# Folded scores, a softmax head on ScalarE, and a reordered start and end in a cross-attention and feed-forward kernel

## The chip, the cores and the metric

One core of one Trainium2 chip runs the whole kernel. The metric is the device time of one execution in microseconds; the median of three runs is given, and one further execution was recorded by the hardware profiler. PE is TensorE, PEld its weight loads, DVE is VectorE, ACT is ScalarE, POOL is GpSimd, and SP issues nearly all DMAs.

## What is computed

For each of 8 batches of 256 positions by 1024 columns, the reference does this (autocorrelation attention per column, then a feed-forward layer with 16 rank-16 experts, which the kernel folds into one weight matrix):

```
corr = ifft(fft(layernorm(x)) * conj(fft(ctx))).real      # along the 256 positions
w, idx = top_k(corr, 11);  w = softmax(w)
out[pos] = sum_i w[i] * ctx[min(idx[i] + pos, 255)]
x = x + tanh(g_xattn) * out
x = x + tanh(g_ffn) * (layernorm(x) @ W.T + b + sum_e probs[e] * (layernorm(x) @ A[e].T) @ B[e].T)
```

## The kernel before

The work is cut into 16 units, a unit being one batch and 512 of its columns, and 16 row tiles j of 128 rows by 1024 columns for the feed-forward layer. x and ctx lie in memory as pairs of rows (row n and its mirror image), so that a transform of 256 positions becomes two products with 128 by 128 tables of cosines and sines. The whole order is written out by hand, for each engine apart: in each engine's block, first come small functions, one for each step, then the list of calls in the order in which that engine issues them, each with its own waits on semaphores. Nothing else sets the order.

A unit u goes through these steps. **Queries:** ACT takes sums and sums of squares of the rows (`row_sums`, `row_squares`), POOL makes scales of them (`query_scales`), ACT normalizes (`normalize_queries`), POOL adds and subtracts the mirror halves (`fold_queries`), PE transforms them (`query_spectra`). **Values:** POOL folds the context rows (`fold_values`), ACT rounds them and POOL takes the rest (`rest_of_values`), PE transforms them (`even_values`, `odd_values`), ACT copies the result to V. **Scores:** DVE multiplies the spectra (`score_products`, `score_sums`), PE transforms them back (`scores`, L268 and L269, two products of 256 columns for each of 4 tiles), ACT copies the scores to SBUF (`copy_scores`), DVE finds the 11 largest (`first_tops`, `last_tops`). **Softmax:** `top_differences` (DVE), `top_exps` (ACT), `top_sums` (DVE), `top_logs` (ACT), `exp_biases` (DVE), `all_exps` (ACT); `choose` (DVE) keeps the chosen ones. **Outputs:** POOL folds the weights (`fold_weights`), PE turns them (`turn_weights`) and transforms them (`even_weights`, `odd_weights`), DVE multiplies with V (`even_products`, `odd_products`, `product_sums`), PE transforms back (`outputs`), DVE adds to x (`add_outputs`). **Feed-forward of row tile j:** statistics on ACT (`output_sums`, `output_squares`), scales on POOL (`row_scales`), `normalize_rows` on ACT, `turn_rows` on PE, rounding on ACT (`round_rows`), the rest on DVE (`rest_of_rows`), `ffn_rounded` (L316) and `ffn_rest` (L323) on PE, `add_ffn` on DVE, and the store. Among the first units, `prepare_weights` (16 calls on each of PE, DVE, ACT and POOL) adds the experts into W.

In the middle of the program each engine repeats one list for each unit k. On PE it is:

```
even_weights(k); turn_rows(k - 3); even_values(k + 2); odd_weights(k); query_spectra(k + 2)
odd_values(k + 2); ffn_rounded(k - 3); scores(k + 2); outputs(k); turn_weights(k + 1); ffn_rest(k - 3)
```

The PSUM buffer tq_ps is shared by the query spectra, the scores and the turned rows: `turn_rows` and `query_spectra` wait until the scores have been copied out (`c_evac`). SP loads the bias into gbias after the last `prepare_weights` of PE (`after_weights`), since gbias holds half of A until then; ACT waits for it in `normalize_rows(0)`.

Of the kernel before, what the change touches and what calls it, by code (L numbers as in the profile page):

```python
# [21 lines left out]
RING = 4  # L22
# [6 lines left out]
QC, QS, OC, OS, IDENT = range(0, 5 * P, P)  # L29
# [12 lines left out]

def build(nc, x, ctx_kv, v_last, g_attn, g_ffn, W, bias, A, B, probs, table, value_table, inverse, out):
    with ExitStack() as ctx:
# [6 lines left out]
        def whole_and_split(name, shape):  # L52
            with nc.sbuf_tensor(name, shape, F32) as whole:
# [10 lines left out]
        xr = sb("xr", [P, RING, 2, D])  # L64
        qh = sb("qh", [P, 2, HALF])
# [18 lines left out]
        top_rel = sb("top_rel", [P, TILES, TOPK])  # L84
        top_sum, exp_bias = (sb(n, [P, TILES]) for n in ("top_sum", "exp_bias"))
# [1275 lines left out]
```

## Time and profile before

| | us |
|---|---|
| median of 3 runs (542.92 to 544.18) | 543.52 |
| profiled execution, its own time | 543.15 |
| its span (first to last instruction) | 541.3 |
| PE busy | 487.4 (90%) |
| DVE busy | 395.1 (73%) |
| ACT busy | 275.4 (51%) |
| POOL busy | 269.5 (50%) |
| PE in the chain that ended last | 82% of the span |
| DMA, fastest of 40 slices | 411 GB/s |

Busy times are sums over one engine's instructions with overlaps counted once; the chain is followed back from the last instruction, at each step to what released it. The mean granted clock of TensorE was 0.989 of full speed.

### The profile page before, as it was taken

How to read it: one execution, taken by the hardware profiler on the slowest of the kernel's cores; microseconds unless marked ns; L12 is line 12 of the kernel's file. 1: busy time of each engine (PE TensorE's matmuls, PEld its weight loads, DVE VectorE, ACT ScalarE, POOL GpSimd, SP SyncE). 2: the span in 40 equal slices, each digit the busy share in tenths (PEclk: the TensorE clock that was granted, in tenths of full speed). 3: DMA queues.
4: the chain of work that ended last, by engine and by line, in shares of the span. 5: the costliest groups of instructions: out<-in, count | busy, mean ns of one | idle time of the engine just before them, and what ended most of it. 6: DMA issues, size and time to landing. Idle time of an engine off the chain costs nothing.

```text
span 541.3 us, 5702 instructions
## 1 busy us (share of the span) xinstructions
PE 487.4 (90%) x1888; PEld 336.1 (62%) x1888; DVE 395.1 (73%) x723; ACT 275.4 (51%) x413; POOL 269.5 (50%) x229
## 2 busy tenths in 40 slices
PE   0399898787899999999999999999999999976996
PEld 0265464444576767676867676777767678742775
DVE  0149999987978787878889797978896765674210
ACT  3538544675756547645655665744673236320600
POOL 1764848578765646355564737373637134300210
PEclk9999999998999999999999999999999999997999
DMA  7990003006001401040204020312000001000010
GB/s 254 411 351 2 1 0 117 1 1 232 1 0 40 157 38 41 17 178 1 79 1 183 12 78 1 118 77 77 2 39 1 39 0 40 39 39 1 39 40 39
DMA packets 9788, 37.71 MB, mean 70 GB/s; under 512 B 1568, under 2 KB 1568, under 8 KB 8736
## 3 DMA queue, kind: packets, MB, share of 16 engines
q1 hardware_dynamic: 9200, 37.36, 18.7%
q8 instruction: 15, 0.25, 0.2%
q14 instruction: 13, 0.11, 0.1%
q10 hardware_dynamic: 560, 0.00, 0.1%
HBM read 28.97 MB, written 8.39 MB: 69 GB/s over the span
## 4 chain that ended last, share of the span: by engine, by line
PE 82%; DVE 6%; ACT 4%; issue 3%; DMA 2%; POOL 2%; SPq 0%; DVEq 0%; ACTq 0%; POOLq 0%
PE fo_ps L316 22%; PE fo_ps L323 10%; PE vo_ps L295 6%; PE vo_ps L296 5%; PE tq_ps L268 5%; PE tq_ps L269 5%; PE tq_ps L227 5%; PE fo_ps L216 3%; PE xw_ps L288 2%; PE xw_ps L283 2%; PE xw_ps L278 2%; PE tq_ps L303 2%; PE xw_ps L289 2%; DMA prob<-in_value_table 2%; PE xw_ps L284 2%
## 5 line engine op out<-in xcount | busy, mean ns | idle before, releaser
L316 PE MATMUL fo_ps<-w_hi,xT_r 128*128 128x512 f32 x256 | 80.5, 396 | 2.7 <-ACT xT_r L565 2.2
L1179 POOL TENSOR_TENSOR prob<-left 128x512 f32<-128x512 f32 x32 | 40.0, 1271 | 84.0 <-DVE left L866 84.0
L316 PE MATMUL fo_ps<-w_lo_r,xT_r 128*128 128x512 f32 x256 | 79.0, 390 | 0.0
L323 PE MATMUL fo_ps<-w_hi,xT_r 128*128 128x512 f32 x256 | 62.5, 396 | 0.0
L316 PEld LDWEIGHTS fo_ps<-w_hi,xT_r 128*128 128x128 f32 x256 | 47.8, 188 | 14.7 <-ACT xT_r L565 2.7
L1152 POOL TENSOR_TENSOR KV<-vt 128x512 f32<-128x512 f32 x16 | 20.6, 1287 | 69.3 <-PE vo_ps L257 52.5
L316 PEld LDWEIGHTS fo_ps<-w_lo_r,xT_r 128*128 128x128 f32 x256 | 48.0, 188 | 10.1
L323 PEld LDWEIGHTS fo_ps<-w_hi,xT_r 128*128 128x128 f32 x256 | 47.4, 188 | 10.1 <-issue 0.5
L833 DVE MAX8 top<-corr 128x8 f32<-128x256 f32 x64 | 22.5, 413 | 35.0 <-ACT corr L511 34.7
L268 PE MATMUL tq_ps<-inv,QX 128*128 128x256 f32 x128 | 39.2, 388 | 4.3 <-DVE QX L825 4.3
L1162 POOL TENSOR_TENSOR KV_r<-KV,KV_r 128x1024 fp32r<-128x1024 f32 x16 | 38.0, 2373 | 7.7 <-ACT KV_r L491 7.7
L295 PE MATMUL vo_ps<-WX,inv 128*128 128x512 f32 x64 | 34.8, 627 | 7.1 <-DVE WX L891 5.5
L511 ACT ACTIVATE corr<-tq_ps 128x1024 f32<-128x1024 f32 x16 | 16.4, 1022 | 47.8 <-PE tq_ps L269 47.8
L910 DVE TENSOR_TENSOR xr<-xr,fo_ps 128x1024 f32<-128x1024 f32 x16 | 19.4, 1213 | 28.6 <-PE fo_ps L323 28.6
L1168 POOL TENSOR_TENSOR xr<-xr,gbias 128x1024 f32<-128x1024 f32 x16 | 38.0, 2383 | 2.9 <-ACT xhat L558 2.9
L255 PE MATMUL vo_ps<-KV_r,vtab_hi 128*128 128x512 f32 x32 | 18.9, 589 | 22.6 <-POOL KV_r L1162 22.6
L269 PE MATMUL tq_ps<-inv,QX 128*128 128x256 f32 x128 | 39.0, 387 | 0.0
L565 ACT ACTIVATE xT_r<-tq_ps 128x1024 fp32r<-128x1024 f32 x16 | 16.4, 1024 | 42.7 <-PE tq_ps L303 42.7
L534 ACT ACTIVATE WX<-xw_ps,g_t 128x1024 f32<-128x1024 f32 x16 | 17.8, 1113 | 33.4 <-PE xw_ps L278 20.4
L296 PE MATMUL vo_ps<-WX,inv 128*128 128x512 f32 x64 | 33.7, 608 | 0.0
L1143 POOL TENSOR_TENSOR eq<-qh 128x512 f32<-128x512 f32 x16 | 20.5, 1282 | 24.8 <-ACT qh L486 20.6
L527 ACT ACTIVATE prob<-corr,exp_bias 128x256 f32<-128x256 f32 x64 | 27.3, 498 | 9.1 <-DVE exp_bias L860 9.1
(108 smaller groups left out, 1158.5 us busy)
## 6 DMA issues: line engine op xcount, KB each, us to landing
xr<-in_x SPq DMA_DIRECT2D x16, 512.0 KB, 3.9
vt<-in_ctx SPq DMA_DIRECT2D x8, 1024.0 KB, 6.6
out<-xr SPq DMA_DIRECT2D x16, 512.0 KB, 2.6
vl<-in_v_last SPq DMA_DIRECT2D x8, 512.0 KB, 4.4
w_lo<-in_W SPq DMA_DIRECT2D x8, 512.0 KB, 16.0
xr<-in_B SPq DMA_DIRECT2D x1, 1024.0 KB, 12.7
xhat<-in_A SPq DMA_DIRECT2D x1, 512.0 KB, 12.8
gbias<-in_A SPq DMA_DIRECT2D x1, 512.0 KB, 13.9
```

The costliest lines, as they stand in the source:

```text
L227: mm(tq_ps[:, n, :], tab[:, c:c + P], src[:, :], start=True, stop=True).then_inc(q_full, 1)
L268: mm(ps, QX[:, 0, cols], inv[:, SC:SC + L], start=True, stop=False)
L269: last = mm(ps, QX[:, 2, cols], inv[:, SS:SS + L], start=False, stop=True)
L295: mm(vo_ps[:, n, :], inv[:, c0:c0 + P], WX[:, p0, :], start=True, stop=False)
L296: last = mm(vo_ps[:, n, :], inv[:, c1:c1 + P], WX[:, p1, :], start=False, stop=True)
L316: mm(fo_ps[:, q, :], xT_hi[:, k, :], wt[:, k, q * HALF:(q + 1) * HALF], start=(k == 0 and wt is w_hi), stop=False)
L323: last = mm(fo_ps[:, q, :], xT_lo[:, k, :], w_hi[:, k, q * HALF:(q + 1) * HALF], start=False, stop=(k == KD - 1))
L527: nc.scalar.activation(prob[:, t, :], corr[:, t, :], ACT.Exp, bias=exp_bias[:, t:t + 1]).then_inc(exp_done, 1)
L833: nc.vector.max(top[:, t, 0:8], corr[:, t, :]).then_inc(top_step, 1)
L1162: ptt(KV_r[:, 0::2, :], KV[:, 0::2, :], KV_r[:, 1::2, :].bitcast(F32), ALU.subtract).then_inc(kv_lo, 1)
L1168: ptt(x_tile(j // 2, j % 2), x_tile(j // 2, j % 2), gbias[:, :], ALU.add).then_inc(gb_added, 1)
L1179: ptt(prob[:, :, f * P:(f + 1) * P], left[:, :, 0:P], left[:, :, P:L], op).then_inc(fold_step, 1)
```

## The change

**Scores.** `scores` makes two products of 128 columns for each of 4 tiles, cosines into one PSUM bank and sines into the other. `copy_scores` (ACT) copies the first bank only, and `unfold_scores` (DVE, new) makes the two halves of 256 scores as its sum and difference with the second bank. What waited for `c_evac` on PE now waits for `corr_done` of DVE. The queries are therefore mirrored about another point and loaded apart from x, as `xq` (another 1 MB for each batch), into a buffer of their own; the ring of x tiles has 3 places in place of 4. **Softmax head.** `top_softmax` on ACT does what `top_differences`, `top_sums` and `exp_biases` did on DVE and `top_exps` and `top_logs` on ACT. **First unit.** DVE takes from POOL `fold_values(0)`, `fold_values(1)`, `rest_of_values(0)` and `fold_queries(0)`, and from ACT the statistics of one of the two first query tiles. **Early products.** PE runs 13 products of zeros before its first real work. **Last batch.** The statistics of the last batch's rows are made by DVE (`layer_stats`, `last_scales`). **Order.** The lists of all engines are written anew, the first five units and the end above all; PE's repeated list keeps its order.

```
 def scores(u, read, count):
...
-                for t in range(TILES):
-                    cols = slice(t * P, (t + 1) * P)
-                    ps = tq_ps[:, t // 2, t % 2 * L:(t % 2 + 1) * L]
-                    mm(ps, QX[:, 0, cols], inv[:, SC:SC + L], start=True, stop=False)
-                    last = mm(ps, QX[:, 2, cols], inv[:, SS:SS + L], start=False, stop=True)
+                for n, (c, plane) in enumerate(((SC, 0), (SS, 2))):
+                    for t in range(TILES):
+                        cols = slice(t * P, (t + 1) * P)
+                        last = mm(tq_ps[:, n, cols], QX[:, plane, cols], inv[:, c:c + P], start=True, stop=True)
                 last.then_inc(c_full, 1)
...
+            def early_products():
+                pe.wait_ge(consts_ready, 2)
+                for _ in range(EARLY):
+                    mm(fo_ps[:, 0, :], WX[:, 0, 0:P], WX[:, 0, :], start=True, stop=True).then_inc(early_done, 1)
+                pe.wait_ge(early_done, EARLY)
+                pe.wait_ge(ld_tab, 16)
...
+            def top_softmax(u):
+                act.wait_ge(top_step, 16 * u + 12)
+                nc.scalar.activation(minus_top[:, :], top[:, :, 0], ACT.Copy, scale=-1.0).then_inc(minus_done, 1)
+                act.wait_ge(minus_done, u + 1)
+                for t in range(TILES):
+                    nc.scalar.activation(top_rel[:, t, :], top[:, t, 0:TOPK], ACT.Exp, bias=minus_top[:, t:t + 1],
+                                         accum_out=top_sum[:, t:t + 1]).then_inc(top_exp_done, 1)
+                act.wait_ge(top_exp_done, TILES * (u + 1))
+                nc.scalar.activation(top_sum[:, :], top_sum[:, :], ACT.Ln).then_inc(log_done, 1)
+                act.wait_ge(log_done, u + 1)
...
+                for t in range(TILES):
+                    nc.scalar.activation(exp_bias[:, t:t + 1], top_sum[:, t:t + 1], ACT.Identity, scale=-1.0,
+                                         bias=minus_top[:, t:t + 1]).then_inc(bias_done, 1)
...
+            def unfold_scores(u):
+                odd = tq_ps[:, 1, :].rearrange("p (t l) -> p t l", t=TILES)
+                dve.wait_ge(c_evac, u + 1)
+                tt(corr[:, :, P:L], corr[:, :, 0:P], odd, ALU.subtract).then_inc(corr_done, 1)
+                dve.wait_ge(corr_done, 2 * u + 1)
+                tt(corr[:, :, 0:P], corr[:, :, 0:P], odd, ALU.add).then_inc(corr_done, 1)
...
+            def layer_stats(u):
+                dve.wait_ge(x1_step, X1_STEPS * (u + 1))
+                for r in range(2):
+                    nc.vector.bn_stats(stats[:, r, u % 2, :], x_half(u)[:, r, :]).then_inc(stats_done, 1)
```

DVE's repeated list (one unit) is now `first_tops(k)`, `add_outputs(k - 2)`, `even_products(k - 1)`, `rest_of_rows(k - 4)`, `add_ffn(k - 5)`, `odd_products(k - 1)`, `score_products(k + 1)`, `last_tops(k)`, `score_sums(k + 1)`, `product_sums(k - 1)`, `choose(k)`, `unfold_scores(k + 1)`.

On SP, about the last calls of `prepare_weights`, this stood before (vt and vl are the context rows, gbias is the bias):

```order
L148 DMA vl<-in_v_last 128x1024
L149 DMA vt<-in_ctx 128x2048
L148 DMA vl<-in_v_last 128x1024
L149 DMA vt<-in_ctx 128x2048
L153 DMA xr<-in_x 128x1024 x2
L167 DMA gbias<-in_b 128x1024
L148 DMA vl<-in_v_last 128x1024
L149 DMA vt<-in_ctx 128x2048
L158 DMA out<-xr 128x1024
```

and this stands there now:

```order
L159 DMA vl<-in_v_last 128x1024
L160 DMA vt<-in_ctx 128x2048
L168 DMA xq_sb<-in_xq 128x2048 x2
L159 DMA vl<-in_v_last 128x1024
L160 DMA vt<-in_ctx 128x2048
L172 DMA xr<-in_x 128x1024 x2
L186 DMA gbias<-in_b 128x1024
L177 DMA out<-xr 128x1024
```

The queries of batches 2 and 3 and the context rows of batch 3 moved ahead of the bias. On PE, from the last `prepare_weights` to the first `turn_rows` (PE's product with gbias is the last of the weights' products), this stood before:

```order
L216 MATMUL fo_ps<-xr,gbias 128x512
L268 MATMUL tq_ps<-inv,QX 128x256
...
L295 MATMUL vo_ps<-WX,inv 128x512
L296 MATMUL vo_ps<-WX,inv 128x512
L295 MATMUL vo_ps<-WX,inv 128x512
L296 MATMUL vo_ps<-WX,inv 128x512
L278 MATMUL xw_ps<-tab,prob 128x128 x8
L283 MATMUL xw_ps<-WX,tab 128x512
L284 MATMUL xw_ps<-WX,tab 128x512
L303 MATMUL tq_ps<-tab,xhat 128x128 x8
```

and this stands there now:

```order
L326 MATMUL vo_ps<-WX,inv 128x512
L327 MATMUL vo_ps<-WX,inv 128x512
L326 MATMUL vo_ps<-WX,inv 128x512
L327 MATMUL vo_ps<-WX,inv 128x512
L248 MATMUL fo_ps<-xr,xhat 128x512
L248 MATMUL fo_ps<-xr,gbias 128x512
L300 MATMUL tq_ps<-inv,QX 128x128 x8
L334 MATMUL tq_ps<-tab,xhat 128x128 x8
L309 MATMUL xw_ps<-tab,prob 128x128 x8
L314 MATMUL xw_ps<-WX,tab 128x512
```

The outputs of unit 2 moved ahead of the last weights, and `turn_weights(3)` and `even_weights(3)` behind the first `turn_rows`. At the end of PE's list, behind the last `ffn_rounded` but two, this stood before (batch 7's last outputs, then row tile 13):

```order
L288 MATMUL xw_ps<-WX,tab 128x512
L289 MATMUL xw_ps<-WX,tab 128x512
L295 MATMUL vo_ps<-WX,inv 128x512
L296 MATMUL vo_ps<-WX,inv 128x512
L295 MATMUL vo_ps<-WX,inv 128x512
L296 MATMUL vo_ps<-WX,inv 128x512
L316 MATMUL fo_ps<-w_hi,xT_r 128x512 x2
...
L323 MATMUL fo_ps<-w_hi,xT_r 128x512 x16
L303 MATMUL tq_ps<-tab,xhat 128x128 x8
```

and this stands there now:

```order
L319 MATMUL xw_ps<-WX,tab 128x512
L320 MATMUL xw_ps<-WX,tab 128x512
L347 MATMUL fo_ps<-w_hi,xT_r 128x512 x2
...
L326 MATMUL vo_ps<-WX,inv 128x512
L327 MATMUL vo_ps<-WX,inv 128x512
L326 MATMUL vo_ps<-WX,inv 128x512
L327 MATMUL vo_ps<-WX,inv 128x512
L354 MATMUL fo_ps<-w_hi,xT_r 128x512 x16
L334 MATMUL tq_ps<-tab,xhat 128x128 x8
```

The last `outputs` moved behind `ffn_rounded(13)`.

## Rows read from the trace of the kernel before

**Rows 1.** Windows: us, PE busy, PEld, DVE, ACT, POOL busy, PEclk, DMA, GB/s

```profile
22.50:194.10 171.60, 157.08 (x543) 98.84 (x544) 143.75 (x282) 100.16 (x154) 113.40 (x95) 0.99 0.23 82
194.10:390.11 196.01, 196.01 (x800) 140.38 (x799) 166.25 (x309) 115.31 (x172) 106.78 (x91) 1.00 0.18 62
390.11:541.30 151.19, 134.36 (x548) 96.85 (x547) 82.61 (x131) 48.27 (x71) 40.52 (x32) 0.97 0.07 28
```

**Rows 2.** Timeline, PE, one unit: start, us, what, count

```profile
249.96 1.02 PE L283 MATMUL xw_ps<-WX,tab 128*128 128x512 f32 x2
...
251.68 1.04 PE L303 MATMUL tq_ps<-tab,xhat 128*128 128x128 f32 x8
...
259.26 0.62 PE L316 MATMUL fo_ps<-w_hi,xT_r 128*128 128x512 f32 x2
...
266.51 0.59 PE L268 MATMUL tq_ps<-inv,QX 128*128 128x256 f32 x2
...
269.97 1.02 PE L295 MATMUL vo_ps<-WX,inv 128*128 128x512 f32 x2
...
277.95 1.02 PE L283 MATMUL xw_ps<-WX,tab 128*128 128x512 f32 x2
```

**Rows 3.** Timeline, weight loads (PEld), between two passes

```profile
252.44 0.19 PEld L236 LDWEIGHTS vo_ps<-KV_r,vtab_hi 128*128 128x128 f32 x1
252.55 0.19 PEld L237 LDWEIGHTS vo_ps<-KV_r,vtab_lo 128*128 128x128 f32 x1
```

**Rows 4.** Timeline, DVE, the same unit

```profile
251.93 1.23 DVE L875 TENSOR_TENSOR WX<-xw_ps,V 128x1024 f32<-128x1024 f32 x1 [1.46 <-issue]
...
271.22 1.41 DVE L833 MAX8 top<-corr 128x8 f32<-128x256 f32 x4 [2.84 <-ACT corr L511]
...
277.53 0.68 DVE L899 TENSOR_TENSOR xr<-xr,vo_ps 128x512 f32<-128x512 f32 x1
```

**Rows 5.** Groups by line, DVE: busy us, mean ns, idle before

```profile
L845 DVE TENSOR_TENSOR top_rel<-top 128x44 f32<-128x44 f32 x16 | 8.4, 525 | 0.1
L860 DVE SCALAR_TENSOR_TENSOR exp_bias<-top_sum,top 128x4 f32<-128x4 f32 x16 | 5.4, 337 | 0.5 <-ACT top_sum L520 0.5
L856 DVE TENSOR_REDUCE top_sum<-top_rel 128x4 f32<-128x44 f32 x16 | 3.1, 191 | 3.0 <-ACT top_rel L516 3.0
```

**Rows 6.** Timeline, ACT, the same unit

```profile
256.69 0.21 ACT L520 ACTIVATE top_sum<-top_sum 128x4 f32<-128x4 f32 x1 [1.07 <-DVE top_sum L856]
256.80 1.04 ACT L478 ACTIVATE vl<-vl 128x1024 f32<-128x1024 f32 x1
```

**Rows 7.** Timeline, start: POOL, ACT and PE

```profile
12.27 1.26 POOL L1152 TENSOR_TENSOR KV<-vt 128x512 f32<-128x512 f32 x1 [11.46 <-DMA vt<-in_ctx]
20.13 2.35 POOL L1162 TENSOR_TENSOR KV_r<-KV,KV_r 128x1024 fp32r<-128x1024 f32 x1
14.42 0.74 ACT L548 ACTIVATE vtab_hi<-prob 128x640 fp32r<-128x640 f32 x1 [2.41 <-DMA prob<-in_value_table]
22.57 0.76 PE L255 MATMUL vo_ps<-KV_r,vtab_hi 128*128 128x512 f32 x1 [22.57 <-POOL KV_r L1162]
...
26.98 1.33 PE L216 MATMUL fo_ps<-xr,gbias 128*128 128x512 f32 x2
```

**Rows 8.** Timeline, about 122 us: SP's queue and ACT

```profile
122.88 0.43 SPq L167 DMA_DIRECT2D gbias<-in_b  x1
128.65 1.15 ACT L544 ACTIVATE gbias<-gbias,g_t 128x1024 f32<-128x1024 f32 x1 [3.32 <-DMA gbias<-in_b]
```

**Rows 9.** Timeline, the end: PE and ACT

```profile
493.19 2.08 PE L295 MATMUL vo_ps<-WX,inv 128*128 128x512 f32 x2 [5.04 <-DVE WX L891]
506.71 3.79 PE L323 MATMUL fo_ps<-w_hi,xT_r 128*128 128x512 f32 x16
508.44 1.25 ACT L558 ACTIVATE xhat<-xr,shift,rstd 128x1024 f32<-128x1024 f32 x1 [1.37 <-POOL shift L1131]
```

**Rows 10.** Windows, columns as in rows 1: a stretch at half clock

```profile
493.00:497.00 4.00, 3.81 (x5) 1.75 (x6) 0.13 (x1) 0.00 (x0) 0.00 (x0) 0.50 0.02 4
```

More of the change, by code:

```diff
@@ L41, with build @@
 X1_STEPS = 3
-def build(nc, x, ctx_kv, v_last, g_attn, g_ffn, W, bias, A, B, probs, table, value_table, inverse, out):
+EARLY = 13
+def build(nc, x, xq, ctx_kv, v_last, g_attn, g_ffn, W, bias, A, B, probs, table, value_table, inverse, out):
     with ExitStack() as ctx:
@@ L592, in _ @@
+            normalize_queries(1)
+            prepare_weights(2)
+            copy_even_values(1)
+            top_softmax(0)
             row_sums(1)
-            row_squares(1)
-            copy_even_values(1)
+            all_exps(0)
             double_last(1)
-            top_exps(0)
-            prepare_weights(2)
+            copy_scores(1)
+            copy_odd_values(1)
             prepare_weights(3)
             prepare_weights(4)
+            row_squares(1)
+            copy_weights(0)
@@ L894, in add_outputs @@
                 rows = x_half(u)
+                if u % 2 == 0:
+                    for r in range(2):
+                        dve.wait_ge(ld_x[u // 2][r], 16)
                 dve.wait_ge(o_full, u + 1)
@@ L930, in _ @@
-            last_tops(0)
+            choose(0)
             prepare_weights(6)
-            choose(0)
+            unfold_scores(1)
             prepare_weights(7)
             first_tops(1)
-            top_differences(1)
+            even_products(0)
             prepare_weights(8)
-            top_sums(1)
-            even_products(0)
+            last_tops(1)
+            odd_products(0)
             prepare_weights(9)
-            last_tops(1)
-            exp_biases(1)
-            odd_products(0)
+            product_sums(0)
@@ L943, in _ @@
+            choose(1)
             score_products(2)
+            add_outputs(0)
             score_sums(2)
-            product_sums(0)
             prepare_weights(10)
-            choose(1)
-            prepare_weights(11)
+            even_products(1)
+            unfold_scores(2)
             first_tops(2)
-            add_outputs(0)
-            top_differences(2)
-            even_products(1)
-            prepare_weights(12)
-            top_sums(2)
-            last_tops(2)
-            exp_biases(2)
@@ L973, in _ @@
             score_sums(4)
-            product_sums(2)
             choose(3)
+            add_outputs(2)
+            unfold_scores(4)
             first_tops(4)
-            add_outputs(2)
-            top_differences(4)
             even_products(3)
```

741 lines of the change are left out of this document (351 added, 390 removed).

## The prediction, made before the changed kernel was run

> **What bounds the kernel now.** I first cut the span into three stretches by windows [rows 1]: 22.50 to 194.10 us (the weights are prepared beside units 0 to 4), 194.10 to 390.11 (seven repeats of the hand-written list), and the end. In the middle PE is busy for all 196.01 of 196.01 us: 28.0 us for each unit, so PE sets the pace, and only less work on PE shortens it. DVE is busy for 166.25 us there, 23.75 us a unit, which leaves it 4.25. In the first stretch DVE is busy for 143.75 of 171.6 us and PE for 157.08: neither is full, they wait for each other, and PE time saved there does not come back by itself. In the end PE is busy for 134.36 of 151.19 us; what it lacks are waits. The timeline of PE in the middle [rows 2] gives each step's place: the scores begin at 266.51 and end at 269.97, 3.46 us. Before 22.57 us PE does nothing, and its first products run at half rate [rows 7].
>
> **1. Folded scores, middle.** Before: 8 products of 256 columns, two passes each, so 16 passes of 3.46 / 16 = 0.216 us. Now 16 passes of 128 columns. In proportion a pass takes 0.108 us, 1.73 in all: 1.73 us saved. Each pass needs its own weight load, though, and no such pass is in the trace. Lower bound of the saving: a load is busy for 0.19 us, and if passes followed each other only that fast, the scores would take 16 x 0.19 = 3.04 us and save 0.42. Upper bound: the proportion. I take the upper one, for two loads stand 0.11 us apart, 252.44 and 252.55 [rows 3], and the nearest row of 128 columns, the turning of the rows, does 8 passes from 251.68 to 252.47, about 0.10 each [rows 2], with a load for each.
>
> A row bears on whether a load runs beside a pass at all. The 32 passes of 512 columns of `ffn_rounded` take 259.26 to 266.51 [rows 2], 0.227 us each, and each has a load of 0.19 us of its own, like those of [rows 3]: that leaves no room for load and pass in turn. The Trainium skill, TensorE: Matmul & The Clock Gate, Part 3 (row/col tiling), says that a weight load overlaps with products in flight only when the row group differs; here all use the whole array. By that rule load and pass would follow each other and folding would save nothing. The trace speaks against it, but not for passes as short as these, so it is rival A.
>
> **2. Does the pace of 26.27 us hold?** I followed one unit through the new lists. From the end of the scores, ACT's copy takes half of 1.02, with its fixed part 0.6, so DVE can begin to unfold 0.7 us later. The unfolding is not in the trace; its nearest row is the add of 512 columns from PSUM, 0.68 us alone (L899, [rows 4]), 0.60 in a row: 1.3 for two that depend on each other. Bounds: 1.2, and 2.4 should each take as long as a 1024-column one (1.2). I take 1.3. Then `first_tops` and `add_outputs` take 271.22 to 278.21, 7.0 us [rows 4]. In sum DVE is ready 9.0 us after the scores' end; PE needs it, for `even_products`, after outputs, turning, `ffn_rest` and `even_weights`, 269.97 to 277.95 and 1.72 more (249.96 to 251.68): 9.7 us [rows 2]. Slack 0.7 us. DVE loses three small operations of 525, 337 and 191 ns [rows 5], 1.05 us, and gains 1.3: 24.0 of 26.27. So it fits, narrowly.
>
> The softmax head puts 10 small activations and 4 accumulator reads on ACT. A small one takes 0.21 us, and the next begins 0.11 after it [rows 6]; with the reads and three waits on itself I take 3 us, between 1.5 (all overlapped) and 6 (0.4 each). It stands behind `copy_odd_values` and is needed by `choose`, 6.5 us later with `all_exps` (1.65) between: 1.5 to 2 us to spare, plus 1.0 that DVE waits for the scores anyway. ACT has 8 us a unit free. The seven repeats become 7 x (28.0 - 26.27) = **12.1 us shorter**.
>
> **3. The start.** Before, the context rows land at 12.27; POOL folds, ACT rounds, POOL takes the rest until 22.48, PE starts at 22.57 [rows 7]. On DVE the four folds take about 0.65 us each (as L899 does; POOL's take 1.26), to 14.9; ACT is busy with the table from 14.42 to 15.1 and then rounds, to 16.15; DVE's rest takes 1.2: PE starts at 17.4, **5.2 us earlier**. Its first products take twice their time until about 28 (1.33 at 26.98 [rows 7] for 1.02), some 2.2 us in all. The 13 products of zeros fill 1.3 to about 15.4 us if the first four run at half rate, so real work should start at full rate.
>
> From there DVE sets the pace. I walked the new lists through to `even_weights(5)` with the durations above: DVE's work from 17.4 is 143.75, plus 3.7 for folds, plus 1.6 for unfolding less what goes: 149.0. To that come DVE's waits. Small ones sum to about 11 us (the largest before and behind the first `turn_rows`, 2.6, 1.7 and 1.7). One is large. `normalize_rows(0)` waits for the bias. Before, the DMA was issued at 122.88, 0.9 behind the last weights, and the bias was there at 128.65 [rows 8]: 6.6 us behind the last weights, with the outputs, the turning and `even_weights(3)` of PE to cover it. Now 1.5 MB of context rows goes ahead of it (3.8 us more at the 411 GB/s of the fastest slice), and on PE only the scores stand between. Worse, `copy_scores(4)` is queued behind it on ACT, `unfold_scores(4)` behind that, and the first `turn_rows` waits for the unfolding. By my walk the last weights are done at 115.5, the bias lands at 124.6, ACT normalizes until 126.9, DVE unfolds at 127.5, having waited since 118.6: **8.9 us** (bounds: 0 if DMAs overlap fully and DVE is late, 12). Sum: 17.4 + 149.0 + 11 + 8.9 = 186.3 against 194.10: **7.8 us shorter**.
>
> **4. The end.** Before, PE waited 5.04 us for the products of unit 15 and then ran its outputs at half clock [rows 9, 10], 6.4 us for 3.4. Now `ffn_rounded(13)`, 7.25 us (259.26 to 266.51 [rows 2]), stands in that gap. From the end of `ffn_rest(12)` PE has `odd_weights` 1.7 and these 7.25, 8.95 us; DVE has `add_ffn` 1.2, `add_outputs` 2.4 (277.53 is its last part), `odd_products` and `product_sums` 2 x 2.3, 8.2 us: no wait is left. In exchange only `ffn_rest(13)`, 3.7 us, covers the last layer norm, where it and `ffn_rounded` did, until 510.5 [rows 9]. That path is: `add_outputs` 2.5, two statistics of 512 columns, not in the trace, 1.2 (by L899; bounds 1.0 and 2.4), four small operations 0.8, POOL's two 1.1, ACT's 1.25 [rows 9]: 6.9, so PE waits **3.3 us** (2.5 to 5). Walking the list from `even_weights(12)` gives 26.3 for that unit and 110.7 to the end: 137.0 against 151.19 [rows 1]: **14.2 us shorter**, 3.5 of it in the scores of units 14 and 15.
>
> **5. Clock.** A wait of 5.04 us was followed by a granted clock of 0.50 [rows 10], 1.2 GHz, for a time that cost 3 us. Now PE waits some 11 us before the first `turn_rows` and 3.3 near the end. The first falls where DVE leads; I add **1.9 us** in all, between 0 and 5.
>
> **Sum.** 12.1 + 7.8 + 14.2 - 1.9 = 32.2. From the span of 541.3: 509.1; plus the 1.85 us around it in the profiled execution (543.15): **511.0 us**. The median before, 543.52, stands 0.4 above that execution. About 0.2% is what a measurement of this kernel can tell from no change, 1.1 us.
>
> **Rivals.** A: *weight loads bind the short passes.* For: the busy 0.19 us of a load; against: the loads 0.11 us apart [rows 3]. The middle saves nothing, the end 5.1 less, the start 2 less: 530. B: *the wait for the bias is hidden*, because DVE reaches it later than I walked. For: DVE has little slack there; against: the DMA order. 8 us less: 503. C: *DVE binds the middle,* since its 0.7 us of slack go in waits I did not see, such as two-input operations beside POOL's. Then the pace is 26.8 to 27.4, and with 8 units 4 to 9 us more: 515 to 520. D, the other side: *the head on ACT binds.* It lies in one row with `choose`, the unfolding and DVE's tops. It decides from about 6.5 us (3 and the slack of 1.75, 1.0 and 0.7), that is 0.5 us for each of 14 instructions; the pace goes beyond 28.0 from 8.3 us on, and each microsecond past 6.5 costs 16: past 8.5 us the 32 us gained are gone. At 9 us: 511 + 16 x 2.5 = 551, slower than before. Against: 0.21 and 0.11 us [rows 6]. That the change doesn't do what it says is small: the new lists show the eight 128-column products in each unit.
>
> **Chances.** Forecast 0.57, with a range of its own from 506 to 516; B 0.16; C 0.15; A 0.10; D 0.02. The range, 502 to 520, holds the forecast, nearly all of B and C, and leaves out A and D and the far ends of the others, under 0.2. Faster 0.97; the same 0.01; slower 0.02.
>
> **What would show it.** Scores of 1.73 us on PE and a unit of 26.3 us with PE full (A: 3.0 or more; C: PE waits for DVE each unit before `odd_weights` or `turn_rows`). A first real product at about 17.4 at full rate. ACT idle for 9 us until the bias lands, followed by DVE's longest wait. The last unit's outputs without a wait before them, and PE idle for about 3 us before row tile 14. I am wrong if the middle repeats at over 27.0 us, or if `even_weights(5)` lies before 181 or behind 191 us.

## The result, and the profile after

The changed kernel takes 527.03 us (median of 4 runs, 525.86 to 528.4) against 543.71 us for the kernel before in the same job: a ratio of 0.970, 95% interval 0.967 to 0.972. It is faster, by 3.0%, where 6% were forecast; 511 us with a range to 520 was too low. The profiled execution took 525.86 us, its span is 524.0 us. Busy shares on its page, to be read beside the table of before:

```profile
PE 481.4 (92%) x1914; PEld 323.0 (62%) x1914; DVE 416.8 (80%) x731; ACT 293.7 (56%) x592; POOL 255.6 (49%) x218
```

The windows cut at the same places as in [rows 1] (the first real product, `even_weights(5)` and `even_weights(12)`; calls are named by their unit here and below, which counts from 0), then three stretches at half clock, a granted clock of 0.50 (us, PE busy, PEld, DVE, ACT, POOL busy, PEclk, DMA, GB/s):

```profile
17.40:194.49 177.09, 149.16 (x542) 90.25 (x543) 150.26 (x285) 113.52 (x235) 103.60 (x89) 0.93 0.30 115
194.49:380.69 186.20, 186.20 (x799) 131.61 (x798) 172.73 (x302) 123.13 (x249) 110.62 (x93) 1.00 0.23 83
380.69:524.00 143.31, 132.31 (x549) 95.35 (x547) 87.66 (x135) 48.87 (x99) 38.33 (x29) 0.97 0.10 37
126.00:134.00 8.00, 0.00 (x0) 0.00 (x0) 1.44 (x3) 4.30 (x6) 0.52 (x1) 0.50 0.31 125
134.00:140.00 6.00, 4.75 (x18) 3.86 (x19) 4.42 (x16) 4.37 (x7) 6.00 (x5) 0.50 0.00 0
491.00:497.00 6.00, 5.30 (x13) 4.14 (x14) 1.23 (x1) 1.78 (x2) 3.24 (x2) 0.50 0.01 3
```

| us of the span | before | forecast | after | missed by |
|---|---|---|---|---|
| start, to `even_weights(5)` | 194.10 | 186.3 | 194.49 | +8.2 |
| middle, seven units | 196.0 | 183.9 | 186.20 | +2.3 |
| end | 151.2 | 137.0 | 143.3 | +6.3 |
| allowance for the clock | | 1.9 | in the rows above | -1.9 |
| span | 541.3 | 509.1 | 524.0 | +14.9 |

**Middle.** PE is still busy for all of it (186.20 of 186.20 us), 26.60 us a unit. Timeline of PE, one unit, with its answer to [rows 2]:

```profile
257.00 0.62 PE L347 MATMUL fo_ps<-w_hi,xT_r 128*128 128x512 f32 x2
...
264.46 1.95 PE L300 MATMUL tq_ps<-inv,QX 128*128 128x128 f32 x16
266.25 1.02 PE L326 MATMUL vo_ps<-WX,inv 128*128 128x512 f32 x2
```

The scores take 266.25 - 264.46 = 1.79 us (forecast 1.73, before 3.46). But `ffn_rounded` takes 264.46 - 257.00 = 7.46 us where it took 7.25, 0.2333 us a pass in place of 0.2267, and `ffn_rest`, whose 16 passes read the same tensor, also grew. The edit touches no line of either. In the same unit, DVE and ACT:

```profile
267.08 0.69 DVE L851 TENSOR_TENSOR corr<-corr,tq_ps 128x512 f32<-128x512 f32 x1 [0.96 <-ACT corr L565]
267.80 0.69 DVE L853 TENSOR_TENSOR corr<-corr,tq_ps 128x512 f32<-128x512 f32 x1
276.26 1.23 DVE L890 TENSOR_TENSOR WX<-xw_ps,V 128x1024 f32<-128x1024 f32 x1 [0.75 <-issue]
258.13 0.20 ACT L571 ACTIVATE heads<-top 128x4 f32<-128x4 f32 x1
260.77 1.71 ACT L590 ACTIVATE prob<-corr,heads 128x256 f32<-128x256 f32 x4
```

The unfolding is 1.41 us (forecast 1.3), DVE waits for the scores (0.96 us) and for the even weights (0.75 us), PE never for DVE, and the softmax head on ACT is 258.13 to 260.77, 2.6 us (forecast 3).

**Start.** The wait for the bias, in PE's, DVE's, ACT's and SP's timelines; the first row is the first real product, the second `outputs(1)`, and the last DVE's `even_products(3)`:

```profile
17.47 0.47 PE L268 MATMUL vo_ps<-KV_r,vtab_hi 128*128 128x512 f32 x1 [2.43 <-DVE KV_r L979]
83.60 2.08 PE L326 MATMUL vo_ps<-WX,inv 128*128 128x512 f32 x2 [5.25 <-DVE WX L906]
121.62 0.48 SPq L186 DMA_DIRECT2D gbias<-in_b  x1
129.70 1.15 ACT L607 ACTIVATE gbias<-gbias,pairs 128x1024 f32<-128x1024 f32 x1 [10.35 <-DMA gbias<-in_b]
132.50 0.69 DVE L851 TENSOR_TENSOR corr<-corr,tq_ps 128x512 f32<-128x512 f32 x1 [8.78 <-ACT corr L565]
134.05 1.94 PE L334 MATMUL tq_ps<-tab,xhat 128*128 128x128 f32 x8 [11.63 <-DVE corr L853]
142.75 1.23 DVE L890 TENSOR_TENSOR WX<-xw_ps,V 128x1024 f32<-128x1024 f32 x1 [4.26 <-issue]
```

The bias is issued at 121.62, lands 8.1 us later, and ACT, DVE and PE stand behind it in turn. After it PE turns the rows at half clock (1.94 us for 1.04), and DVE, which had lost 8.78 us, loses another 4.26 to PE's slow products. **End**, PE:

```profile
489.49 1.09 PE L334 MATMUL tq_ps<-tab,xhat 128*128 128x128 f32 x8 [3.21 <-ACT xhat L621]
491.70 1.22 PE L347 MATMUL fo_ps<-w_hi,xT_r 128*128 128x512 f32 x2 [1.11 <-ACT xT_r L628]
...
497.68 0.63 PE L347 MATMUL fo_ps<-w_lo_r,xT_r 128*128 128x512 f32 x2
```

The wait of 5.04 us before the last outputs [rows 9] is gone. The one of 3.21 us before row tile 14 is as forecast (3.3); what follows is not: the 14 passes from 491.70 to 497.68 take 5.98 us, and 14 x 0.2333 = 3.3 at full clock.

### The profile page after: what moved, and what is told of

It reads as the page before. It is cut to its first block, busy times and chain, and to the rows that moved or that the text cites. A ratio compares the mean times of both kernels' runs of the same rounds, so it can differ in the third digit from the quotient of the medians.

```text
span 524.0 us, 5956 instructions
## 1 busy us (share of the span) xinstructions
PE 481.4 (92%) x1914; PEld 323.0 (62%) x1914; DVE 416.8 (80%) x731; ACT 293.7 (56%) x592; POOL 255.6 (49%) x218
## 4 chain that ended last, share of the span: by engine, by line
PE 73%; ACT 3%; DVE 2%; issue 2%; DMA 2%; POOL 0%; SPq 0%; DVEq 0%; ACTq 0%; POOLq 0%
PE fo_ps L347 23%; PE fo_ps L354 11%; PE vo_ps L326 5%; PE vo_ps L327 5%; PE tq_ps L300 4%; PE tq_ps L259 4%; PE tq_ps L334 3%; PE xw_ps L309 3%; PE xw_ps L319 2%; PE xw_ps L314 2%; PE xw_ps L315 2%; PE xw_ps L320 2%; DMA gbias<-in_b 2%; PE vo_ps L287 1%; PE vo_ps L289 1%
## 5 line engine op out<-in xcount | busy, mean ns | idle before, releaser
L347 PE MATMUL fo_ps<-w_hi,xT_r 128*128 128x512 f32 x256 | 83.2, 406 | 2.7 <-ACT xT_r L628 2.2
L347 PE MATMUL fo_ps<-w_lo_r,xT_r 128*128 128x512 f32 x256 | 81.7, 400 | 0.0
L354 PE MATMUL fo_ps<-w_hi,xT_r 128*128 128x512 f32 x256 | 64.7, 405 | 0.0
L597 ACT ACTIVATE WX<-xw_ps,pairs 128x1024 f32<-128x1024 f32 x16 | 17.8, 1115 | 37.7 <-PE xw_ps L309 34.4
L890 DVE TENSOR_TENSOR WX<-xw_ps,V 128x1024 f32<-128x1024 f32 x16 | 19.6, 1224 | 21.0 <-issue 11.5
L300 PEld LDWEIGHTS tq_ps<-inv,QX 128*128 128x128 f32 x256 | 30.9, 192 | 4.7 <-DVE QX L846 3.6
L565 ACT ACTIVATE corr<-tq_ps 128x512 f32<-128x512 f32 x16 | 9.5, 595 | 43.1 <-PE tq_ps L300 43.1
L300 PE MATMUL tq_ps<-inv,QX 128*128 128x128 f32 x256 | 31.4, 276 | 1.5 <-DVE QX L846 1.5
L334 PE MATMUL tq_ps<-tab,xhat 128*128 128x128 f32 x128 | 17.5, 282 | 14.8 <-DVE corr L853 11.6
L621 ACT ACTIVATE xhat<-xr,shift,rstd 128x1024 f32<-128x1024 f32 x16 | 19.7, 1232 | 17.9 <-POOL shift L1172 16.5
L939 DVE TENSOR_TENSOR xT_r<-tq_ps,xT_r 128x1024 fp32r<-128x1024 f32 x16 | 19.5, 1218 | 12.0 <-ACT xT_r L628 12.0
```

The lines of the kernel that those rows point to most:

```text
L300: last = mm(tq_ps[:, n, cols], QX[:, plane, cols], inv[:, c:c + P], start=True, stop=True)
L334: last = nc.tensor.transpose(tq_ps[:, k // 4, k % 4 * P:(k % 4 + 1) * P], xhat[:, k * P:(k + 1) * P], ident)
L347: mm(fo_ps[:, q, :], xT_hi[:, k, :], wt[:, k, q * HALF:(q + 1) * HALF], start=(k == 0 and wt is w_hi), stop=False)
L354: last = mm(fo_ps[:, q, :], xT_lo[:, k, :], w_hi[:, k, q * HALF:(q + 1) * HALF], start=False, stop=(k == KD - 1))
L621: nc.scalar.activation(xhat[:, :], x_tile(b, r), ACT.Identity, bias=shift[1][:, b, r:r + 1], scale=rstd[1][:, b, r:r + 1]).then_inc(xhat_d ...
L890: tt(WX[:, 0:2, :], xw_ps[:, :, :], K, ALU.mult).then_inc(p2e_done, 1)
```

## The experiments

Two things were open after the result: what makes the passes of `ffn_rounded` slower, and how much of the rest is the waits, and how much the clock behind them. Times are given with their ratio to the kernel before in the same job, since that one read 542.2 to 543.7 us from job to job; stages are read from each run's profile.

**e1, e2: the place of xT in SBUF.** The change makes `top_rel` smaller and adds `heads`, both declared ahead of xhat, xT and gbias, which therefore start 160 bytes behind the end of `top`, where they started 256 behind it before (if each small tensor takes a multiple of 32 bytes). e1 in the changed kernel:

```
-        top_rel = sb("top_rel", [P, TILES, TOPK], BF16)
-        heads = sb("heads", [P, 3, TILES])
...
         gbias = sb("gbias", [P, D])
+        top_rel = sb("top_rel", [P, TILES, TOPK], BF16)
+        heads = sb("heads", [P, 3, TILES])
```

> The changed kernel with top_rel and heads declared behind gbias, so that xhat, xT and gbias start 160 bytes lower in SBUF, at the same offset within 256 bytes as in the kernel before (there they start 256 bytes behind the end of top). Theory P (place): the passes of ffn_rounded take 0.2333 us in the changed kernel and 0.2267 before because xT, their stationary operand, starts at an odd place in SBUF. Then they take 0.2267 again, a unit in the middle 26.27 to 26.3 us, and the time falls by 48 passes x 0.0067 x 16 row tiles = 5.1 us, from 527 to about 522. Rival Q: the passes are slower for another reason (less idle time between them, a power limit, the traffic of the other engines): they stay at 0.2333, the unit at 26.6 us and the time at 527.

e2 in the kernel before (`top_rel` behind gbias, `minus_half`, `g_t` and `pr` in its place):

> The kernel before, with small tensors exchanged so that xhat, xT and gbias start 96 bytes lower, at the offset that they have in the changed kernel (160 bytes behind the end of top); nothing else is changed. Theory P: ffn_rounded's passes take 0.2333 us in place of 0.2267, a unit takes 28.3 in place of 28.0 us, and the time rises by about 5 us, to 548.5. Rival Q: all stays, 543.5.

e1: 523.61 us, ratio 0.964 (0.962 to 0.966), 3.0 us below the change by the ratios, where I had expected 5.1. Its stages give 0.5 us at the start (from `turn_rows(0)` to `even_weights(5)`), 1.9 in the middle and 1.4 at the end, 3.8 together; its profile lost 1.8 us at the very start to a half clock (e6). e2: 547.06 us, ratio 1.008 (1.006 to 1.010): slower by 4.4 us, from an edit that changes no instruction's work. PE's timeline of e1, from one pair of passes to the scores (30 passes from 258.80 are 6.81 us, 0.227 each), and of e2 (28 passes from 261.18 to 267.72 are 6.54 us, 0.2336 each):

```profile
258.80 0.62 PE L347 MATMUL fo_ps<-w_lo_r,xT_r 128*128 128x512 f32 x2
...
265.61 1.95 PE L300 MATMUL tq_ps<-inv,QX 128*128 128x128 f32 x16
```

```profile
261.18 0.63 PE L316 MATMUL fo_ps<-w_lo_r,xT_r 128*128 128x512 f32 x2
...
267.72 0.62 PE L316 MATMUL fo_ps<-w_lo_r,xT_r 128*128 128x512 f32 x2
```

A unit takes 26.33 us in e1 and 28.27 in e2 (28.0 before). The place it is, in both kernels and both directions.

**e13 to e16: which tensor, and what start.** One execution each, read for the pass alone (521.75, 525.38, 526.77 and 525.48 us in all). e13 puts xT alone directly behind `top`; the others start xhat, xT and gbias 64, 32 and 128 bytes behind `top`, by moving other small tensors.

> The changed kernel with xT alone moved, to directly behind top (where no odd bytes stand ahead of it); xhat and gbias stay 160 bytes or 160 bytes plus whole tensors behind the end of top, as in the changed kernel. Theory X: the place of xT, the stationary operand of ffn_rounded and ffn_rest, is what costs; their passes take 0.2267 us. Rival Y: the place of xhat or gbias does it; they stay at 0.2333.

> The changed kernel with top_rel (96 bytes in SBUF) moved behind gbias, so that xhat, xT and gbias start 64 bytes behind the end of top in place of 160. Theory 64: what counts is a start at a multiple of 64 bytes, so the passes take 0.2267 us. Rival 128 or more: only a multiple of 128 or 256 bytes will do, and they stay at 0.2333 or lie between.

> The changed kernel with xhat, xT and gbias starting 32 bytes behind the end of top (one tensor of 24 bytes, which takes 32, stands ahead of them). Theory 64: 32 is half way, as 160 and the place in e2 are, so the passes take 0.2333 us. Rival: 160 bytes is slow for another reason (its distance from some other tensor), and 32 bytes gives 0.2267.

> The changed kernel with xhat, xT and gbias starting 128 bytes behind the end of top. xT's passes were fast (0.2267 us) with 0 and 256 bytes ahead, slow (0.2333) with 32, 64 and 160. Theory 128: a start at a multiple of 128 bytes is enough, and they take 0.2267. Rival 256: it is not, and they take 0.2333.

| start of xT behind whole tensors, bytes (if small tensors take multiples of 32) | pass, us | runs |
|---|---|---|
| 0 | 0.227 | e1, e13 |
| 32, 64, 128 | 0.233 | e15, e14, e16 |
| 160 | 0.233 | the change, e2 |
| 256 | 0.227 | before |

It is xT, the stationary operand (e13, in which xhat and gbias keep their 160 bytes). My theories of 64 and of 128 bytes both fell; the slow starts are all those that are no multiple of 256, but only two of the starts tried are, so 256 is the smallest step that these runs allow, not one that they prove. All starts but 0 rest on the rounding to 32 bytes, which no trace shows.

**e3: the bias out of the way.**

```
                 if j == 0:
-                    scale_bias()
                     act.wait_ge(prep_full, 2 * KD)
...
             round_rows(0)
+            scale_bias()
```

> The changed kernel with the scaling of the bias taken out of normalize_rows(0) on ScalarE and put behind round_rows(0), so that neither the first row tile nor copy_scores(4) and unfold_scores(4) wait for the bias. Theory W: the wait for the bias (8.8 us on VectorE, 11.6 on TensorE) and the half clock of some 17 us that follows it are a loss in full. Then TensorE's wait before the first turn_rows falls from 11.6 to 1 to 3 us, the fifth even_weights moves from 194.5 to about 183 to 185, and the time falls by 9 to 12 us, to 515 to 518. Rival V: VectorE is late there anyway, since its work and other waits set the end of the start; the wait comes back as others and the time falls by less than 4 us, to 523 to 527.

515.39 us, ratio 0.951 (0.948 to 0.954), 10.3 us below the change by the two ratios. PE's wait before the first `turn_rows`:

```profile
126.92 1.67 PE L334 MATMUL tq_ps<-tab,xhat 128*128 128x128 f32 x8 [2.75 <-DVE corr L853]
```

`even_weights(5)` stands at 185.32 (194.49 in the change), though this execution lost 1.5 us at its very start (e6). Theory W holds; V, that VectorE's other work would give the wait back, is refuted.

**e4, e5: the waits stay, the clock doesn't fall.** e4 put constant products into the waits, `filler(12, p2o_done, 4)` ahead of `outputs(1)` and `filler(27, p2o_done, 6)` ahead of `turn_rows(0)`:

```
+            def filler(n, read, count):
+                pe.wait_ge(read, count)
+                for _ in range(n):
+                    mm(xw_ps[:, 0, :], tab[:, 0:P], inv[:, 0:512], start=True, stop=True)
```

> The changed kernel with products of constants into xw_ps on TensorE, 12 ahead of outputs(1) and 27 ahead of turn_rows(0), in the two longest waits of the start (5.25 and 11.6 us); the waits for the products and for the bias stay as they are. They keep TensorE busy, so if its granted clock falls because it idled, it stays at 1.0 there. Theory C: the half clock behind the two waits (6.8 and 17 us in the records) costs 3 to 6 us that VectorE then waits; the clock records show 1.0 from 80 to 145 us and the time falls by 3 to 6 us, to 521 to 524. Rival D: VectorE sets the pace there and a slow TensorE is hidden: the clock stays at 1.0 but the time falls by less than 1 us. Rival E: the clock falls all the same, for another reason than TensorE's idling.

541.57 us, ratio 0.999: I had counted 0.43 us a product and they take 0.86, so the fillers themselves were late work. The clock behind the second was 1.00 all the same: E, another reason than the idling, is refuted there. e5 has 6 and 13 of them, and 3 ahead of `turn_rows(14)`.

> The changed kernel with constant products into xw_ps (0.86 us each) filling TensorE's waits: 6 ahead of outputs(1), 13 ahead of turn_rows(0), 3 ahead of turn_rows(14), 5.2, 11.2 and 2.6 us for waits of 5.25, 11.63 and 3.21 us. (In e4_filled_waits, which used 12 and 27 of them, each took twice what I had counted, so they outlasted the waits by 5 and 11 us; the granted clock stayed at 1.0 behind the second.) Theory C, the half clock behind the waits is a cost of its own: the clock stays at 1.0, outputs(1) take 3.4 in place of 5.3 us, from the third even_weights to the fourth 24.3 in place of 26.1 us, row tile 14 some 3 us less, and the time falls by 5 to 8 us, to 519 to 522. Rival D, hidden behind VectorE: the time falls by less than 2 us.

522.66 us, ratio 0.964 (0.960 to 0.967), 3.2 us below the change by the ratios. Windows of e5 behind the bias, from `even_weights(3)` to `even_weights(4)`, and in row tile 14 (the changed kernel has 26.10 us at 0.93 in place of the second), then DVE's `even_products(3)`:

```profile
134.00:140.00 6.00, 3.54 (x20) 2.11 (x18) 4.44 (x14) 5.97 (x9) 3.55 (x2) 1.00 0.00 0
140.17:164.51 24.34, 23.33 (x98) 15.87 (x98) 22.02 (x41) 16.90 (x34) 17.77 (x16) 1.00 0.00 1
489.00:495.00 6.00, 4.84 (x24) 3.93 (x25) 1.23 (x1) 2.16 (x2) 4.74 (x2) 1.00 0.14 57
142.25 1.23 DVE L898 TENSOR_TENSOR WX<-xw_ps,V 128x1024 f32<-128x1024 f32 x1 [0.80 <-issue]
```

From `turn_rows(0)` to `even_weights(5)` e5 takes 194.03 - 137.01 = 57.0 us, the change 194.49 - 134.05 = 60.4: the half clock behind the bias cost 3.4, and DVE's wait for the even weights is where it shows, 0.80 us in place of 4.26. From `even_weights(13)` to the end it takes 114.0 against 116.6: 2.6 in row tile 14. `outputs(1)` take 3.4 in place of 5.7 us, 2.2 less; but their filler waited for xw_ps, began 2.5 us late and took 7.11 us in place of 5.2, so they ended 2.0 us later all the same, and `turn_rows(0)` came 3.0 us later. Less than I expected, then, by this filler; the stages refute D.

**e6: two more early products** (`EARLY = 15`).

> The changed kernel with 15 in place of 13 early products of zeros. In the profiled run of the changed kernel the clock was 1.0 from the first real product on, but in e1 and e3 it fell to 0.5 for about 3.4 us at 18.8 us, after 2.8 us in which TensorE had done nothing (15.0 to 17.8), and the first even_weights lay 1.5 to 1.8 us later. Theory: TensorE's idle time between the early and the first real products decides this; with 15 of them it is 1.1 us, the clock stays at 1.0 and the time falls by 0 to 1.8 us, to 525.5 to 527. Rival: it falls all the same, or the real products now wait for the early ones, and the time stays at 527 or rises by 0.5.

525.39 us (524.83 to 525.77), ratio 0.967 (0.965 to 0.969), against 0.970 (0.967 to 0.972): no difference that the intervals tell. The traces tell more. With 13, PE idles for 2.4 us ahead of the first real product in the change's profile, and five profiled executions (e1, e3, e7, e12, e15) idle for 2.9 to 3.3 us; four of them (all but e12) then ran at half clock for a while, here e1:

```profile
15.00:18.00 3.00, 0.20 (x1) 0.23 (x2) 2.08 (x3) 2.81 (x4) 0.00 (x0) 1.00 1.02 414
18.00:22.00 4.00, 4.00 (x10) 2.57 (x10) 2.58 (x4) 1.02 (x1) 0.00 (x0) 0.60 1.03 411
```

That puts their `even_weights(0)` at 51.2 to 51.7 us, where the other profiles of the changed order, but for e4, have 49.5 to 49.9. In e6 the idle time is 1.86 us and the clock stays, but with 13 it stayed in most profiles too, so that two more products secure it is not shown.

**e7: the last outputs back ahead of `ffn_rounded(13)`**, the order of before.

> The changed kernel with the last outputs ahead of ffn_rounded(13), as in the kernel before. Theory: ffn_rounded(13), 7.5 us, is what hides the products of unit 15; without it TensorE waits some 5 us ahead of outputs(15), runs them at half clock (3 us), but then has 11.3 us of row tile 13 beside the last statistics and waits for no xhat(14) (3.2 us less) and runs row tile 14 at full clock (3.2 us less). Then the order itself is worth little: +5 +3 -3.2 -3.2 = +1.6, from 0 to +3 us, 527 to 530. Rival, by my prediction (no wait is left and 14 us are gained in the end): undoing it costs 5 to 8 us, 532 to 535.

530.90 us, ratio 0.978. From `even_weights(13)` to the end 530.1 - 409.5 = 120.6 us against 116.6: the order is worth 4.0 us, between what I expected and what the rival did. The wait is longer than I had it, and its half clock is there; in exchange the wait before `turn_rows(14)` is gone:

```profile
480.64 2.08 PE L326 MATMUL vo_ps<-WX,inv 128*128 128x512 f32 x2 [6.87 <-DVE WX L906]
```

**e8: the last statistics back on ScalarE** (`output_sums(7)`, `output_squares(7)`; `layer_stats` and `last_scales` out).

> The changed kernel with the statistics of the last batch on ScalarE again (two sums and two squares of 1024 columns, about 1.3 us each) and POOL's three small operations, in place of VectorE's. Theory: they lie on the chain between add_outputs(15) and xhat(14), where VectorE's take 1.8 us (485.17 to 486.95) and ScalarE's would take 5.2; TensorE's wait before turn_rows(14) grows from 3.2 to 6.5 us, and the half clock behind it lasts longer: +4 to +6 us, 531 to 533. Rival: the clock spell stays the same, +3.4 us, 530.4.

530.37 us, ratio 0.977. The end takes 120.6 us too, 4.0 more: 3.2 in the wait and 0.9 in the turning, which now runs at half clock. `ffn_rounded(14)` loses nothing more (10.03 us, the change 10.20), against what I had expected.

```profile
493.17 1.97 PE L334 MATMUL tq_ps<-tab,xhat 128*128 128x128 f32 x8 [6.42 <-ACT xhat L621]
```

**e9, e10: what VectorE and ScalarE have to spare in the middle.** One execution each (525.42 and 525.09 us).

```
+                if 6 <= u <= 12:
+                    tt(QX[:, 2:4, :], tq_ps[:, :, :], K[:, ::-1, :], ALU.mult).then_inc(extra, 1)
```

> The changed kernel with one product of 1024 columns (score_products' second) made twice in units 6 to 12, about 1.2 to 1.3 us more of VectorE for each unit in the middle. My prediction gave VectorE 0.7 us to spare at its tightest place (rival C: that it binds there); the trace of the changed kernel shows it idle for 0.96 us before the unfolding and 0.75 us before the even products. Theory S (slack of about 1.7 us): a unit stays at 26.6 us and TensorE does not wait. Rival C (slack of 0.7 us): a unit grows by 0.5 to 0.6 us, to 27.1 to 27.2.

> The changed kernel with the four small exponentials of top_softmax made twice in units 6 to 11 (the same results), some 1.3 to 1.6 us more of ScalarE between last_tops and choose. My prediction gave the head 3 us and 3.5 us of slack before it would bind (rival D). The trace of the changed kernel shows it at 2.6 us. Theory: the unit stays at 26.6 us and choose moves by nothing. Rival D: the head is on the path and the unit grows by more than 0.5 us.

Both leave the unit at 26.60 us. e10's second set takes 1.3 us of ScalarE (232.22 to 233.50) and DVE's waits stay at 0.96 and 0.75: D, refuted by the plain run already, has room to spare. e9 tells less than meant. It adds 1.24 us of VectorE, but DVE's busy time per unit rises only from 24.68 to 24.94: later in the unit `score_sums` took 1.23 and 1.09 us in the change, beside the end of a sum and a copy of POOL, and take 0.68 each in e9, where they begin when that copy has ended. Timelines of DVE and POOL, first the change, then e9:

```profile
260.46 1.23 DVE L845 TENSOR_TENSOR QX<-QX 128x512 f32<-128x512 f32 x1
261.62 1.09 DVE L846 TENSOR_TENSOR QX<-QX 128x512 f32<-128x512 f32 x1
259.84 1.30 POOL L1191 TENSOR_TENSOR KV<-KV,vl 128x512 f32<-128x512 f32 x1
261.09 1.07 POOL L1193 COPY KV<-vl 1x512 f32<-1x512 f32 x1
```

```profile
261.31 0.68 DVE L849 TENSOR_TENSOR QX<-QX 128x512 f32<-128x512 f32 x1
261.90 0.68 DVE L850 TENSOR_TENSOR QX<-QX 128x512 f32<-128x512 f32 x1
260.67 0.60 POOL L1197 COPY KV<-vl 1x512 f32<-1x512 f32 x1
```

So only 0.3 us of the slack were used up (DVE's wait for the scores is 0.66 in place of 0.96), and its full size is not measured. Rival C is refuted by the plain run: PE never waits in the middle.

**e12: SP's order.** `load_values(3)` behind `after_weights(2)`.

> The changed kernel with load_values(3), 1.5 MB of context rows, behind the bias on SP, as in the kernel before. Theory by my prediction: those 1.5 MB delay the bias by some 3 us; without them it lands 5 to 6 us after its issue in place of 8.1, TensorE's wait before the first turn_rows falls from 11.6 to about 9, the time by 2.5 to 3.5 us, to 523.5 to 524.5. Rival: the transfers of x and of the bias itself are what takes the time, and the wait stays at over 11 us; or the later context rows hold up POOL's fold_values(6) and give it back: no change, 527.

522.19 us, ratio 0.962 (0.959 to 0.964), 4.4 us less than the change by the ratios. The bias is used 6.1 us behind its issue (121.65) in place of 8.1, and PE waits 9.54 us:

```profile
127.75 1.15 ACT L607 ACTIVATE gbias<-gbias,pairs 128x1024 f32<-128x1024 f32 x1 [8.26 <-DMA gbias<-in_b]
128.80 1.22 ACT L621 ACTIVATE xhat<-xr,shift,rstd 128x1024 f32<-128x1024 f32 x1
```

By the stages 2.0 us are the wait and 1.8 the clock, which is back at 1.00 sooner here (from `even_weights(3)` to `even_weights(4)` 24.3 us, the change 26.1); I had expected nothing of the clock, and no run shows why it is back sooner.

**e11: all the priced parts together**: xT moved, the bias late, 15 early products, and fillers ahead of `outputs(1)` (6, into tq_ps), `turn_rows(0)` (3) and `turn_rows(14)` (3).

> The changed kernel with the parts that the other runs priced: xhat, xT and gbias at the place in SBUF that they had before (-5 us), the bias scaled behind round_rows(0) (-11), 15 early products (-1), and constant products in TensorE's three waits that remain, 6 ahead of outputs(1), now into tq_ps (free there, so that they start at once), 3 ahead of turn_rows(0), 3 ahead of turn_rows(14) (-2, -1, -2.6). If the prices add up: 527 - 5 - 11 - 1 - 2 - 1 - 2.6, about 504.5 (503 to 507), a unit of 26.3 us and a clock of 0.99 or more. If some are the same loss counted twice, 508 to 512.

505.29 us (504.91 to 506.5), ratio 0.931 (0.929 to 0.933), below both kernels; against the change 0.931 / 0.970 = 0.96. The sum of the prices comes out within 1 us. Its three stages, to be read beside those of the change, and a window in row tile 14:

```profile
17.80:179.45 161.65, 150.13 (x561) 90.29 (x560) 149.79 (x284) 113.38 (x234) 103.38 (x89) 1.00 0.33 125
179.45:363.72 184.27, 184.27 (x799) 131.60 (x798) 172.60 (x302) 123.22 (x250) 110.59 (x93) 1.00 0.23 83
363.72:504.50 140.78, 132.14 (x555) 95.61 (x553) 87.58 (x135) 48.88 (x99) 38.59 (x29) 0.99 0.10 38
475.00:480.00 5.00, 5.00 (x18) 3.98 (x17) 0.00 (x0) 0.00 (x0) 2.29 (x1) 0.76 0.00 0
```

The start is 15.0 us shorter, the middle 1.9, the end 2.5. The filler ahead of `outputs(1)` starts at once here, and `even_weights(2)` comes at 95.98 in place of 98.10 us: the half clock of `outputs(1)` cost 2.1 us of the span. The filler ahead of row tile 14 did not hold the clock in this profile, though it did in e5: `ffn_rounded(14)` takes 8.98 us, where e5 has 7.57 and the change 10.20. The five executions, with spans of 503.1 to 504.7 us and granted clocks of 1.0 to 0.997, differ by about as much.

## Why the prediction was wrong, by its own steps

The steps that failed are the clock's allowance (1.9 us for 8.2), the durations of untouched products, which the prediction took as unchanged without saying so (xT, 3.8 us), and the walks of the start and the end (4.4 us). The time of the scores, the stall behind the bias and the waits of the end came out as forecast.

**Step 1, the scores: right.** 1.79 us for a forecast 1.73; both limits of the pass, the proportion and the 0.19 us of a load, were decided for the proportion. Each of the 256 loads of the group is busy for 192 ns, and the passes follow each other at 0.112:

```profile
L300 PEld LDWEIGHTS tq_ps<-inv,QX 128*128 128x128 f32 x256 | 30.9, 192 | 4.7 <-DVE QX L846 3.6
```

Rival A is refuted. The Trainium skill, TensorE: Matmul & The Clock Gate, Part 3 (row/col tiling), has loads overlap products in flight only where the row group differs; here every load uses all rows, and by that rule 16 passes would have taken at least 16 x 0.19 = 3.0 us. The measured 1.79 us decide against that sentence for these products.

**Step 2, the pace of 26.27 us: it came out at 26.60.** What failed is the silent assumption that the untouched products keep their durations. 0.27 us a unit is the place of xT (26.60 against e1's 26.33), 0.06 the scores. My reasoning on DVE and ACT held where it mattered: unfolding, head and slack are as forecast, C and D are refuted. DVE's busy time is 24.68 us a unit, though, for a forecast 24.0: I had taken 1.05 us off for three small operations by their means over the whole program, and the longest two have 0.30 and 0.15 us in the middle of the kernel before, where the means are 0.53 and 0.34. It cost no time. The miss of 2.3 us is 1.9 for xT and 0.4 for the scores.

**Step 3, the start: the stall was right, its price was not.** The first product at 17.47 (forecast 17.4) at full rate, DVE's wait of 8.78 (8.9), PE's of 11.63 (some 11). But the first `turn_rows` came 5.2 us later than I had it (134.05 against 128.8, that is 127.5 and 1.3 of unfolding). 2.2 of these are `outputs(1)` at half clock (2.1 by e11) behind a wait of PE of 5.25 us, which the prediction does not name and gave no clock; the other 3.0 are error of the walk and are not taken apart. Behind it another 3.0 us were lost: 3.4 of half clock and 0.5 for xT in two row tiles (e1), less 0.9 of error the other way. Seen from DVE, its work in the start was 150.26 us for a forecast 149.0, and its waits were 177.09 - 150.26 = 26.8 us for a forecast 19.9. The stall itself, 10.3 us by e3 with the clock that hangs on it, ate the whole gain of the start: VectorE had saved 5.2 us at the front and 143.75 us of its work had grown to 150.26.

**Step 4, the end: the waits were right, 6.3 us were missed.** 2.6 are the half clock of row tile 14 (e5), 1.4 the place of xT (e1 and e13 take 141.9 and 141.8 us from `even_weights(12)` to the end, the change 143.3). The other 2.3 are waits of 0.49 and 0.33 us and error of my walk, and are not taken apart. e7 and e8 show that both edits of the end pay, 4.0 us each.

**Step 5, the clock: the term of the sum that was mis-sized most.** I added 1.9 us; outputs, bias and row tile 14 cost 2.2 + 3.4 + 2.6 = 8.2. I had priced only two of three waits, and these by the one row of before in which a half clock ran out beside outputs; behind the bias VectorE, which leads there, was not ahead but empty-handed, so every slow product of PE was its wait too (4.26 us in one place, 0.80 in e5 at full clock). The Trainium skill, TensorE: Matmul & The Clock Gate, Part 1 (HAM oscillation), reckons that a stretch at half clock costs half its length. Row tile 14 comes near it: of 5.98 us for work of 3.3, 2.7 are lost.

Together: clock 8.2 - 1.9 = 6.3, xT 0.5 + 1.9 + 1.4 = 3.8, scores 0.4 and the walks' errors 3.0 - 0.9 + 2.3 = 4.4, the 14.9 us of the table. The last 4.4 us are a remainder, for which no run shows a cause. Rival B, a hidden wait for the bias, is refuted by the trace; e3 shows that what it would have brought is there to be taken, by one moved call.

## What to carry to other kernels

When a change frees time ahead of a load or a barrier, ask who is queued behind the waiting instruction. Here the bias, first used at 166.5 us, was scaled at 129.70, and that call stood ahead of the copy that everyone needed; moving it gave 10 us. Price each wait of the matrix engine twice, once for itself and once for the slower products behind it, and remember that these land on whoever waits for them. And look at the order of small declarations: one that shrinks moves what lies behind it, so compare the durations of untouched instructions before and after.

## What the runs showed of the hardware

- A copy of one row by POOL (0.60 us in e9) and two sums of 512 columns by DVE (0.68 each in e9), all within SBUF, take 1.07 and 1.23 and 1.09 us when they meet each other and the end of a sum of POOL. The Trainium skill, SBUF — State Buffer (Terms), has the loser of the port pair shared by VectorE and GpSimd wait for the whole instruction. The ends of the rows alternate, POOL at 261.14, DVE at 261.69, POOL at 262.16, DVE at 262.71 us, as such waiting in turn would have it, but no run here excludes a slower pace of both.
- Idle times of up to 2.61 us between the products of zeros and the first real one were followed by a granted clock of 1.0 in every profile, 2.87 to 3.26 us by 0.5 in four of five. The idle time alone does not tell: behind waits of 0.72 and 1.11 us around `turn_rows(14)` the clock was 0.50 from 474 to 477 us in e11, and behind 0.64 and 1.11 us at the same place it stayed at 1.0 in e5.
